# Transposes of P and of the second norm by DMA, in a block of attention and feed-forward

**Trace summary.** How to read it: one execution, slowest core, us unless ns; L and a number is a source line. 1 busy time by engine, 2 the same in 40 slices (tenths; PEclk the granted TensorE clock), 3 DMA queues, 4 the chain that set the end, 5 groups by cost and what they waited for, 6 DMA issues and landing times.

```text
span 2949.5 us, 48004 instructions; the slowest of 8 cores (2929.1 to 2949.5 us)
## 1 busy us (share of the span) xinstructions
PE 2836.1 (96%) x16704; PEld 1499.9 (51%) x16704; DVE 1701.9 (58%) x3349; ACT 847.8 (29%) x1558; POOL 154.3 (5%) x273
## 2 busy tenths in 40 slices
PE   4899999999999999999999999999999999999998
PEld 3566666666666664444444444444444444444443
DVE  5655555555555564544565555555566566765566
ACT  5655544444444443223322222222200000000000
POOL 1010000000000000000000000000000000000000
PEclk9999999999999999999999999999999999999999
DMA  8461313223131557576666666777468667976664
GB/s 237 130 112 32 71 28 74 48 50 73 29 70 53 103 164 248 203 212 165 149 143 143 143 144 143 150 165 168 121 160 205 157 168 182 235 176 168 159 170 159
DMA packets 120957, 406.17 MB, mean 138 GB/s; under 512 B 11924, under 2 KB 52884, under 8 KB 99732
## 3 DMA queue, kind: packets, MB, share of 16 engines
q0 software_dynamic: 40528, 177.23, 32.0%
q1 hardware_dynamic: 75844, 209.10, 22.1%
q10 hardware_dynamic: 4352, 16.78, 2.1%
HBM read 426.13 MB, written 92.27 MB: 176 GB/s over the span
## 4 chain that ended last, share of the span: by engine, by line
PE 89%; DMA 4%; DVE 3%; issue 2%; ACT 1%; DVEq 0%; SPq 0%; POOL 0%; ACTq 0%; POOLq 0%
PE pk L799 26%; PE pk L838 23%; PE pk L370 16%; PE pk L362 9%; PE pk L392 7%; PE pk L454 2%; PE ptr L432 2%; PE pk L415 1%; DMA w1s<-w_l 1%; DMA l2b<-l_sp 1%; DMA xb<-x_ctx 1%; PE pk L418 1%; DVE eb L993 1%; DMA es<-er 1%; PE ptr L789 1%
## 5 line engine op out<-in xcount | busy, mean ns | idle before, releaser
L838 PE MATMUL pk<-w1s,aq 128*128 128x512 f16 x2560 | 585.1, 383 | 6.5 <-DVE eb L990 5.9
L799 PE MATMUL pk<-xop,w0r 128*128 128x512 f16 x2048 | 476.3, 381 | 0.0
L838 PEld LDWEIGHTS pk<-w1s,aq 128*128 128x128 f16 x2560 | 252.3, 99 | 316.3 <-issue 20.8
L799 PE MATMUL pk<-xop,w0s 128*128 128x512 f16 x1536 | 364.8, 380 | 3.3 <-DVE w0s L905 3.3
L993 DVE TENSOR_TENSOR eb<-eb,pk 128x512 f32<-128x512 f32 x368 | 250.3, 686 | 198.7 <-PE pk L838 198.1
L799 PEld LDWEIGHTS pk<-xop,w0r 128*128 128x128 f16 x2048 | 200.8, 98 | 241.9 <-issue 3.8
L838 PE MATMUL pk<-w1s,as 128*128 128x512 f16 x1024 | 249.8, 385 | 28.8 <-DVE eb L993 28.8
L513 ACT ACTIVATE pb<-pk,sm 128x512 f16<-128x512 f32 x256 | 176.0, 687 | 273.2 <-DVE sm L598 270.7
L799 PEld LDWEIGHTS pk<-xop,w0s 128*128 128x128 f16 x1536 | 150.7, 98 | 186.2 <-issue 6.3
L392 PE MATMUL pk<-wo,oT 128*128 128x512 f16 x1024 | 229.0, 381 | 4.8 <-DVE yb L626 4.8
L598 DVE TENSOR_REDUCE sm<-pk 128x1 f32<-128x512 f32 x256 | 177.2, 692 | 27.4 <-DVE pk L593 1.4
(11 more groups left out here) (98 smaller groups left out, 3229.0 us busy)
## 6 DMA issues: line engine op xcount, KB each, us to landing
w0r<-w_l POOLq DMA_DIRECT2D x64, 1024.0 KB, 11.9
aq<-g_sp SPq DMA_DIRECT2D x40, 1280.0 KB, 8.0
g_sp<-gst SPq DMA_DIRECT2D x64, 640.0 KB, 4.0
w1s<-w_l POOLq DMA_DIRECT2D x64, 512.0 KB, 10.7
aq<-g_sp SPq DMA_DIRECT2D x32, 960.0 KB, 6.8
es<-er SPq DMA_DIRECT2D x144, 128.0 KB, 2.3
xb<-x_ctx POOLq DMA_DIRECT2D x17, 1024.0 KB, 5.8
yb<-x_ctx SPq DMA_DIRECT2D x16, 1024.0 KB, 6.8
```

The costliest lines, as they stand in the source:

```text
L799: ins = tn.matmul(bank(u, which), lhs[:, k, :], xblk(tp, rhs_blk)[:, k * 512:(k + 1) * 512], start=(first and k == 0), stop=(k == 7), skip ...
L838: ins = tn.matmul(bank(u, which), alhs(u, lblk, k), w1blk(p0 + k, bblk), start=(first and k == 0), stop=(k == nk - 1), skip_group_check=no ...
```

**Old kernel.**

| | before |
|---|---|
| time of two runs | 2950.84 and 3128.78 us |
| profiled execution, its own time | 2951.04 us |
| its span, slowest of 8 cores | 2949.5 us (2929.1 to 2949.5) |
| mean granted TensorE clock by core | 0.989 to 0.995 |
| TensorE busy | 2836.1 us, 96% |
| VectorE busy | 1701.9 us, 58% |
| ScalarE busy | 847.8 us, 29% |
| TensorE busy between 200 and 400 us | 200.00 us |
| VectorE and ScalarE busy there | 115.31 and 101.88 us |
| DMA engines busy there, mean share | 0.31 |
| TensorE's transposes of P, first and last start | 138.3 and 1124.6 us |
| DMA engines busy, 1300 to 1320 us | 0.86 |

**Computes.**

```python
# x: (2, 8192, 2048) f32; 16 heads of 128; windows of 512 keys
x = x + attn(layernorm(x))
x = x + ffn(layernorm(x))

def attn(x):
    q, k, v = (heads(x @ W.T) for W in (Wq, Wk, Wv))
    q, k = rope(q), rope(k)              # pairs (2i, 2i+1) turned by cos, sin
    kw = concat(previous block of k, own block of k)     # 1,024 keys, blocks of 512
    vw = concat(previous block of v, own block of v)
    s = where(j > i and j <= i + 512, q @ kw.T * 128**-0.5, -inf)
    return (softmax(s) @ vw) @ Wo.T

def ffn(x):                              # x as float16
    d = gelu(x @ W0.T + bias0).astype(float16)           # 8,192 wide
    return d @ W1.T + bias1
```

**Patch.** P's transposes move from TensorE to transposing DMAs of SyncE's queue, straight from pb to pt, and ScalarE's copies of them go. There are now eight buffers of pb and three of pt and ptb, and a group's triangle masks come 14 keys after its last transpose (8 in the last unit), where it was 2. Rope's exchange of halves is done by VectorE in the multiply with the sines, as two multiplies of 64 partitions. First-norm tiles use two PSUM banks throughout. The second norm's tiles come back from DRAM by transposing DMAs. TensorE waits for the last part of oT only in the fourth quarter of an item. The sums of x and of the first w0 tile are made at earlier keys, and the descriptors' scratch of GpSimd's DMAs is halved.

```diff
-DMA_SCRATCH = 16384
+DMA_SCRATCH = 8192
...
-T_KEY = [k + 6 for k in S_KEY]
-G_KEY = [T_KEY[4 * g + 3] + 2 for g in range(NGRP)]
+T_KEY = [k + 4 for k in S_KEY]
+G_KEY = [T_KEY[4 * g + 3] + (14 if g < 56 else 8) for g in range(NGRP)]
 V_KEY = [k + 4 for k in G_KEY]
...
-R_KEY = [4 * i + 10 for i in PAIR_LAST]
+R_KEY = [4 * i + 7 for i in PAIR_LAST]
...
-T_LL = table((t, max(wq(t) + 28, L2T_KEY[t] - 12 if t < 2 else
-                     L2T_KEY[t - 2] + 4)) for t in range(8))
-T_L2T = table(enumerate(L2T_KEY))
-T_L2E = table((t, k + 1) for t, k in enumerate(L2T_KEY))
-T_TSUM = table([(0, L2T_KEY[7] + 4)])
+T_LL = table((t, max(wq(t) + 34, 4 * NPROJ + 70 + 4 * t)) for t in range(8))
+T_TSUM = table((p, 4 * (NPROJ + 51) + 6 * p) for p in range(4))
+T_W0S = table([(0, 4 * (NPROJ + 58))])
...
                 if w % 16 == 0:
-                    tn.wait_ge(sOT[b % 2], 32 * (b // 2 + 1))
+                    tn.wait_ge(sOT[b % 2], 16 * (b // 2 + 1))
+            if q == 3 and w % 16 == 0:
+                tn.wait_ge(sOT[2 + b % 2], 16 * (b // 2 + 1))
...
-        def pe_ptrans(tn, s):
-            tn.wait_ge(fs["sNorm"], s + 1)
-            if s >= 1:
-                tn.wait_ge(fs["sPTc"], s)
-            ins = None
-            for j in range(4):
-                c = (s % 2) * 512 + j * 128
-                ins = tn.transpose(ptr[1][:, c:c + 128],
-                                   pb[s % 4][:, j * 128:(j + 1) * 128], idh[:])
-            ins.then_inc(fs["sT"], 1)
...
-            v.wait_ge(sSw[r % 3], 32 * (r // 3 + 1))
+            v.wait_ge(fs["sEv"], PAIR_LAST[r] + 1)
...
-            v.tensor_tensor(w, w, sb, OP.mult).then_inc(fs["sRm"], 1)
+            v.tensor_tensor(w[0:64], e[64:128], sb[64:128], OP.mult
+                            ).then_inc(fs["sRm"], 1)
+            v.tensor_tensor(w[64:128], e[0:64], sb[0:64], OP.mult
+                            ).then_inc(fs["sRm"], 1)
+            v.wait_ge(fs["sRm"], 3 * r + 2)
             v.tensor_tensor(e, e, cb, OP.mult).then_inc(fs["sRm"], 1)
...
+        def sp_ptrans(sp, s):
+            g, qc = divmod(s, 4)
+            sp.wait_ge(fs["sNorm"], s + 1)
+            if qc == 0 and g >= 3:
+                sp.wait_ge(fs["sPV"], g - 2)
+            sp.dma_start_transpose(
+                pt[g % 3][:, qc * 512:(qc + 1) * 512].rearrange(
+                    "p (j c) -> p j c", j=4), pb[s % 8][:]
+            ).then_inc(sPT[s % 8], 16)
...
         def load_l2(s, t):
             s.wait_ge(sLs[t % 2], 16 * (t // 2 + 1))
-            if t < 2:
-                s.wait_ge(fs["sRope"], NPAIR)
-            else:
-                s.wait_ge(fs["sL2T"], 2 * (t - 1))
-            s.dma_start(l2b[t % 2][:], l2_sp[t * 128:(t + 1) * 128, :]
-                        ).then_inc(sLL[t % 2], 16)
+            for r in range(2):
+                s.dma_start_transpose(
+                    x_dst(t, r), l2_sp[t * 128:(t + 1) * 128,
+                                       r * 1024:(r + 1) * 1024]
+                ).then_inc(sXd[t // 8], 16)
...
                 for u in range(NU1):
                     tp, m = divmod(u, 32)
-                    if 10 + u < 16:
-                        load_l2(s, 10 + u)
+                    if 1 <= u < 9:
+                        load_l2(s, 7 + u)
...
-                    if 1 <= u <= 8:
-                        x_evac_v(v, 7 + u)
-                    if 10 <= u < 14:
-                        x_tsum(v, 1, u - 10)
+                    if 16 <= u < 20:
+                        x_tsum(v, 1, u - 16)
```

More of the change, by code:

```diff
@@ L72 @@
 S_KEY = [44 + (7 * s) // 2 + max(0, 16 - s // 4) for s in range(NSTEP)]
-T_KEY = [k + 6 for k in S_KEY]
-G_KEY = [T_KEY[4 * g + 3] + 2 for g in range(NGRP)]
+T_KEY = [k + 4 for k in S_KEY]
+G_KEY = [T_KEY[4 * g + 3] + (14 if g < 56 else 8) for g in range(NGRP)]
 V_KEY = [k + 4 for k in G_KEY]
 PAIR_LAST = [i for i in range(NPROJ) if item(i)[2] != "v" and item(i)[3] == 1]
-R_KEY = [4 * i + 10 for i in PAIR_LAST]
-NTWO = 12
+R_KEY = [4 * i + 7 for i in PAIR_LAST]
 TR_KEY = ([-20, -15, -10, -5] + [4 * t for t in range(8)]
           + [32, 37, 42, 47, 52, 58, 64, 70])
-TR_GAP = [0] * NTWO + [3] * (NT0 - NTWO)
 def wq(t):
     return 4 * NPROJ + 16 * t
-L2T_ITEM = [max(4 * t + 12, 20 + 2 * t) for t in range(8)]
-L2T_KEY = [4 * (NPROJ + w) for w in L2T_ITEM]
 T_S = table(enumerate(S_KEY))
@@ L102 @@
 T_N = table((s, k + 3) for s, k in enumerate(S_KEY))
-T_C = table((s, k + 1) for s, k in enumerate(T_KEY))
 T_O = table((g, k + 2) for g, k in enumerate(V_KEY))
@@ L106 @@
 T_EV = table((i, 4 * i + 4) for i in range(NPROJ))
-T_SW = table((r, 4 * i + 5) for r, i in enumerate(PAIR_LAST))
 T_RM = table(enumerate(R_KEY))
 T_RA = table((r, k + 1) for r, k in enumerate(R_KEY))
[L110 to L113, removed]
+T_TR = table(enumerate(TR_KEY))
+T_TE = table((t, k + 2) for t, k in enumerate(TR_KEY))
 T_ST = table((t, k - 5) for t, k in enumerate(TR_KEY))
@@ L229, in build_nc @@
     sss = at("sss", [128, CTX], F16, 164864)
-    pb = [at(f"pb{j}", [128, 512], F16, 169984 + 1024 * j) for j in range(4)]
-    pt = [at(f"pt{j}", [128, 2048], F16, 174080 + 4096 * j) for j in range(2)]
-    ptb = [at(f"ptb{j}", [128, 512], F16, 182272 + 1024 * j) for j in range(2)]
+    pb = [at(f"pb{j}", [128, 512], F16, o) for j, o in enumerate(
+        [169984 + 1024 * j for j in range(4)] + [188416, 189440]
+        + [218112, 219136])]
+    pt = [at(f"pt{j}", [128, 2048], F16, o)
+          for j, o in enumerate((174080, 178176, 212992))]
+    ptb = [at(f"ptb{j}", [128, 512], F16, o)
+           for j, o in enumerate((182272, 183296, 217088))]
     ost = [at(f"ost{j}", [128, 512], F16, 184320 + 1024 * j) for j in range(4)]
@@ L253, in build_nc @@
            at("gst1", [128, 4 * 640], F16, 202752)]
-    l2b = [at(f"l2b{j}", [128, D], F16, 188416 + j * 4096) for j in range(2)]
     b1t = at("b1t", [128, 1024], F32, 73728)
@@ L286, in build_nc @@
             "sTe0", "sTe1", "sItem", "sEv", "sRm", "sRope", "sS", "sPc",
-            "sMax", "sExp", "sNorm", "sT", "sPTc", "sG", "sPV", "sO", "sYe",
-            "sL2T", "sXeD", "sXeA", "sXt", "sB0", "sW0S", "sF1P", "sF1E",
+            "sMax", "sExp", "sNorm", "sG", "sPV", "sO", "sYe",
+            "sXt", "sB0", "sW0S", "sF1P", "sF1E",
             "sF1A", "sGsum", "sGst0", "sGst1", "sAS", "sW1S", "sF2P",
@@ L297, in build_nc @@
         sWK, sWV, sWQ = sems("sWK", 2), sems("sWV", 2), sems("sWQ", 2)
-        sSw, sOst, sOT, sWo = sems("sSw", 3), sems("sOst", 4), sems("sOT", 2), sems("sWo", 4)
-        sXw, sYs, sLs, sLL = sems("sXw", 4), sems("sYs", 4), sems("sLs", 2), sems("sLL", 2)
+        sPT, sOst, sOT, sWo = sems("sPT", 8), sems("sOst", 4), sems("sOT", 4), sems("sWo", 4)
+        sXw, sYs, sLs, sXd = sems("sXw", 4), sems("sYs", 4), sems("sLs", 2), sems("sXd", 2)
         sW0L, sW1L, sA = sems("sW0L", 3), sems("sW1L", NW1), sems("sA", 3)
@@ L316, in build_nc @@
         pv_bank = pk[:, 2048:2560]
-        def tr_bank(t, r):
-            return ptr[1 if r == 1 and t < NTWO else 0]
         def pe_transpose(tn, t, r):
@@ L326, in pe_transpose @@
                     tn.wait_ge(fs["sCst"], 16)
[L327 to L331, removed]
-            else:
-                tn.wait_ge(fs["sTe0"], t)
-                tn.wait_ge(fs["sTe1"], t)
+            if t >= 1:
+                tn.wait_ge(fs["sTe1" if r else "sTe0"], t)
             ins = None
@@ L337, in pe_transpose @@
                 ins = tn.transpose(
-                    tr_bank(t, r)[:, j * 128:(j + 1) * 128],
+                    ptr[r][:, j * 128:(j + 1) * 128],
                     lnb[t % 2][:, (8 * r + j) * 128:(8 * r + j + 1) * 128],
@@ L449, in pe_pv @@
                     if j < 4:
-                        p = pt[g % 2][:, qc * 512 + j * 128:
+                        p = pt[g % 3][:, qc * 512 + j * 128:
                                       qc * 512 + (j + 1) * 128]
                     else:
-                        p = ptb[g % 2][:, qc * 128:(qc + 1) * 128]
+                        p = ptb[g % 3][:, qc * 128:(qc + 1) * 128]
                     ins = tn.matmul(pv_bank[:, qc * 128:(qc + 1) * 128],
@@ L487, in act_tevac @@
             sc.wait_ge(fs["sTr"], 2 * t + 2)
-            sc.copy(ln1_dst(t, 1), tr_bank(t, 1)[:, :].rearrange(
+            sc.copy(ln1_dst(t, 1), ptr[1][:, :].rearrange(
                 "p (k c) -> p k c", k=8)).then_inc(fs["sTe1"], 1)
@@ L510, in act_exp @@
             if s >= 4:
-                sc.wait_ge(fs["sT"], s - 3)
+                sc.wait_ge(fs["sNorm"], s - 3)
+            if s >= 8:
+                sc.wait_ge(sPT[s % 8], 16 * (s // 8))
             j = s % 4
-            sc.activation(pb[j][:], sc_bank(s), AF.Exp,
+            sc.activation(pb[s % 8][:], sc_bank(s), AF.Exp,
                           bias=nmax[:, j:j + 1], accum_out=sums[:, j:j + 1]
                           ).then_inc(fs["sExp"], 1)
[L517 to L524, removed]
         def act_out(sc, g):
@@ L581, in dve_rope_add @@
             u, b, isq = rope_cols(r)
```

(79 more changed lines are left out.)

**Forecast.** TensorE was taken as the bound: 57 us for P's transposes, 14 for the second norm's, 6.1, 4.8 and 3.3 of waits and 3 for banks and oT sum to 88, less 6 for stalls: 82 gained, 2869 us, range 2845 to 2925.

**Outcome.** New time over old: 0.9739, so faster.

The changed kernel took 2883.33 us in the median of 11 runs (2863.04 to 3296.53), the kernel before 2981.63 us in the median of 10 (2949.16 to 3404.83). Both lists hold executions in which cores ran at a lower granted clock and took longer; without them the ratio is 0.9739, with a 95% interval of 0.9686 to 0.9793, so the kernel became 2.6% faster. The profiled execution took 2868.42 us, with a span of 2866.9 us against 2949.5 us.

The account below looks back on a forecast made before the run.

Parts of the forecast that it names:

- The main term: Attention, TensorE: removing 1,024 transposes of P at about 55.6 ns each gains 57 us.
- the banks: First norm's two PSUM banks, taken together with the parted oT waits: 3 us gained.
- the stalls: 6 us off the gain for late transposes, the start, the hand-over to the output projection and crowding of other DMAs.
- The second norm's transposes and the waits about them: Second norm: 256 transposes, 14 us, and l2b waits, 6.1 us; earlier sums end feed-forward waits of 4.8 and 3.3 us.
- Transposing DMAs keep pace: 256 transposing DMAs of 128 KB and 32 of 256 KB lie off TensorE's path if they keep pace.
- The forecast's way to 3090 us: Attention: transposing DMAs at 4.5 us each in one queue lose 223 us over 256 steps; slower by over 2%, chance 0.14.
- Rope on VectorE: One more VectorE multiply for each of 72 rope pairs, off TensorE's path if it keeps pace.

**Why the forecast was right, and which terms were off.**

The forecast was 2869 us in a range of 2845 to 2925 us, faster by over 2%. The span fell by 82.6 us where 82 were forecast; by the timed ratio of 0.9739 it is 77 us of the 2951 us of the profiled run before. The main term was right in mechanism and nearly in size. That the total is this close is partly luck: the banks were worth about 10 us more than forecast and the stalls cost about 12 us more.

The main cause is that TensorE, which in attention was busy almost without a gap, no longer transposes P, the matrix of attention's weights. That is about 50 of the 85 us by which the mean over the cores fell. It is shown: with P's transposes put back on TensorE and nothing else moved (1,008 of the 1,024), the mean span over the cores rose from 2854.7 us to 2907.8 us (to 2901.5 us on the six cores with the higher granted clock). With P's whole old way put back, ScalarE's copies included, it rose by 49.9 us over a run that differed only in that way.

Of the rest, the second PSUM bank for the first norm's later tiles is 11 to 14 us, and some 20 us are left for all else. The kernel with P's old way and the single bank, everything else changed, had a mean span of 2919.0 us against 2939.1 us before.

Point by point:

- **P's transposes, 57 us forecast, about 50 measured.** The forecast priced a transpose by the distance between starts in a full queue (0.89 us for sixteen, 55.6 ns) and not by the record's 219 ns or the group's 97 ns of busy time each; those would have given 224 and 99 us. That price held. The Trainium skill ("TensorE: Matmul & The Clock Gate", section Wait — 56ns, not 53.3ns?) gives 55.6 ns from start to start for a matmul of 128 columns at the higher clock, and the trace agrees. The rest of the 57 us went into waits that attention now has, 9.6 us where there were 0.3: with fewer columns per step, VectorE's merges and now and then a late transpose show.
- **First norm's two banks and oT's parts, 3 us forecast: this step was mis-sized.** With the single bank restored the mean span rose by 14.4 us, and the output projection began 11.1 us later. TensorE had waited 14.7 us for ScalarE's copies out of the shared bank, where it waited 0.5 us with two. The rows to price it stood in the trace before, 8.9 us for these copies and 3.0 us for P's first copy out of the same bank:

```profile
PE ptr L337 <- ACT ln1T L488: 8.9, 9, 2.5
PE ptr L432 <- ACT pt L522: 3.0, 1, 3.0
```

- **oT's parts** were not tested alone. Before, TensorE lost 4.8 us inside the output projection, all of it for VectorE's sum with the residual and none for oT, so nothing shows a gain from them.
- **The second norm's transposes and the waits about them, 28 us forecast (14 for the transposes, 6.1 for their loads, 4.8 and 3.3 for the sums), some 20 us left.** The stages of the output projection and the first product became 25.4 us shorter together, and some of that is P's last transposes. The old waits all went; a new one of 8.3 us came in the first product, 7.3 of it when ScalarE stood for the last store of y. No run separates these terms.
- **Stalls, 6 us forecast, 17.9 measured:** 9.6 us in attention and 8.3 us in the first product on the slowest core. This term was a third of what came. The waits in attention are the same ones that brought 57 us down to 50; they are not to be taken off twice. Against the 12 us missing here stand the 8 to 11 us by which the banks were worth more than forecast.
- **Transposing DMAs keep pace: right.** One holds SyncE's queue for 1.18 us and lands in 2.5 us in the median, against 3.7 us from one attention step of 128 queries to the next. The forecast's way to 3090 us, with 4.5 us for each, did not come. Where weights load they take 14 us and more, and the program leaves nearly that time between a group's last transpose and its use.
- **Rope on VectorE, counted as a cost off the path: this left out what the move buys.** The multiply split in two costs VectorE 59 us of busy time. What that costs the kernel was not separated; the 5.0 us that TensorE now waits for VectorE's merges in attention may be part of it. But the move is also what lets the rest pay. With rope's exchange of halves left as DMAs in the queue of the transposes, the kernel ran at 0.9978 of the time before, 69.6 us of mean span worse than without them; VectorE then stood up to 13.4 us for DMAs that took 17.3 us to land. Issued from ScalarE's queue they still cost 22.5 us. In both runs rope's multiplies also stood 3 keys later (a key is a quarter of a projection item), and no run separates that.

The halved scratch of GpSimd's DMAs was not tested alone; with all else that is not P's way or the bank it lies within the 20 us.

**What to carry to other kernels.**

Where TensorE has no gaps, price what leaves it by the distance between starts in a full queue; neither a record's duration nor a group's busy time is the price. When work moves to the DMA engines, look for the stretches where they are full and take the landing time there, not the median. Ask too which small DMA with little slack shares the queue or the engines: here rope's exchange of halves, two DMAs of 128 KB, would have eaten nearly the whole gain if left there. And add up the waits on a shared PSUM bank even at the start of a kernel: TensorE's 14.7 us there cost 11 to 14 us of the kernel's time.

**What the runs showed of the hardware.**

- A transposing DMA of 128 KB from SBUF to SBUF landed in 2.5 us in the median and held the issuing queue for 1.18 us; plain DMAs of 128 KB between partition halves landed in 2.3 us and held it for 0.46 and 0.59 us.
- While GpSimd's loads had 72% of the DMA engines, the same transposes took 14.0 us in the median of five, and 18.6 us at worst over the run.
- VectorE's multiplies that read partitions 64 to 127 and write 0 to 63, and the other way round, took 0.687 and 0.685 us for 1,024 columns on 64 partitions, as long as one on 128 partitions (0.685 us): half the partitions saved nothing.
